# Layer 0 graph attention: denominator matmuls in groups of four source chunks, first adjacency tiles requested one block earlier

**Profile.** One profiled execution on the slowest core, in us unless ns is written; L12 is line 12 of the kernel. 1 busy time (PEld: TensorE's weight loads), 2 busy tenths in 40 slices (PEclk: granted clock), 3 DMA queues, 4 the chain that ended last, 5 costly groups with the idle time before them and its releaser, 6 DMA issues. The chain is left out here.

```text
span 4154.9 us, 38701 instructions
## 1 busy us (share of the span) xinstructions
PE 2308.5 (56%) x8603; PEld 1352.1 (33%) x8604; DVE 2707.5 (65%) x9650; ACT 838.8 (20%) x2176; POOL 2155.3 (52%) x2268
## 2 busy tenths in 40 slices
PE   8799469487799833453462453354344345345345
PEld 3333244236446422332231232232232223123124
DVE  7655332547324287777777777777777777777775
ACT  0265110010023111221121121121122122112112
POOL 0000110113200077777777777777777777777773
PEclk9899778659898966775775675676576577677567
DMA  4220114015431433333333333333333333333332
GB/s 150 85 81 31 47 54 165 9 38 165 125 129 42 137 97 102 103 102 102 102 103 102 101 103 103 103 104 102 101 102 103 102 103 104 102 103 102 103 102 62
DMA packets 179884, 402.46 MB, mean 97 GB/s; under 512 B 43707, under 2 KB 92867, under 8 KB 170948
## 3 DMA queue, kind: packets, MB, share of 16 engines
q0 software_dynamic: 103424, 279.19, 23.6%
q1 hardware_dynamic: 62404, 114.47, 8.1%
q10 hardware_dynamic: 13824, 6.30, 0.5%
HBM read 392.84 MB, written 6.95 MB: 96 GB/s over the span
## 5 line engine op out<-in xcount | busy, mean ns | idle before, releaser
L1757 POOL DMA_INDIRECT table_rows<-in_tables,row_i x2048 | 2020.0, 986 | 639.3 <-issue 623.1
L1908 DVE SCALAR_TENSOR_TENSOR kv<-table_rows,w,kv 128x256 f32<-128x256 f32 x1920 | 920.1, 479 | 604.8 <-DMA table_rows<-in_tables,row_i 604.5
L1786 PE MATMUL psum<-ident,kv 128*128 128x128 f32 x129 | 58.0, 449 | 1269.8 <-ACT ring L1845 1269.8
L1773 PE MATMUL psum<-ring 128*128 128x512 f32 (+3 forms) x656 | 471.0, 875 | 49.5 <-ACT ring L1849 49.5
L1786 PEld LDWEIGHTS psum<-ident,kv 128*128 128x128 f32 x129 | 22.8, 177 | 1297.0 <-issue 1205.4
L1803 PE MATMUL psum<-ring,kv 128*128 128x128 f32 x2238 | 298.0, 289 | 88.3 <-ACT ring L1856 75.3
L1844 ACT ACTIVATE ring<-psum,neg_m 128x1792 f32<-128x1792 f32 (+14 forms) x122 | 137.4, 1126 | 1023.9 <-DVE neg_m L2000 1023.7
L1803 PEld LDWEIGHTS psum<-ring,kv 128*128 128x128 f32 x2238 | 271.2, 198 | 124.9 <-ACT ring L1856 113.4
L1773 PEld LDWEIGHTS psum<-ring 128*128 128x128 f32 x656 | 183.8, 303 | 278.9 <-issue 190.3
L772 POOL MEMSET zero<- 128x2560 f32 x1 | 2.2, 2232 | 467.5 <-POOLq L155 467.5
L635 PE MATMUL psum<-a_pos,G_pos 128*128 128x512 f32 x384 | 183.0, 613 | 19.0 <-DVE m_neg L568 19.0
(11 more groups left out here) (532 smaller groups left out, 4393.2 us busy)
## 6 DMA issues: line engine op xcount, KB each, us to landing
ring<-in_adjT SPq DMA_DIRECT2D x80, 1024.0 KB, 4.9
table_rows<-in_tables,row_i POOLq DMA_INDIRECT x2048, 2.8
node_w<-in_fff_w SPq DMA_DIRECT2D x192, 64.0 KB, 2.1
node_w<-in_fff_w ACTq DMA_DIRECT2D x96, 64.0 KB, 2.0
node_w<-in_fff_w POOLq DMA_DIRECT2D x96, 64.0 KB, 2.3
ew<-in_moe_w SPq DMA_DIRECT2D x8, 514.0 KB, 3.9
l_ew<-in_l_ew SPq DMA_DIRECT2D x1, 1536.0 KB
h_scat<-zero SPq DMA_DIRECT2D x1, 1280.0 KB, 5.3
```

The costliest lines, as they stand in the source:

```text
L1757: pool.indirect_dma_start(rows[:, t % SLOTS, k, :], None, io["tables"], bass.IndirectOffsetOnAxis(ap=row_i[:, t % SLOTS, k:k + 1], axis=0) ...
L1773: ins = pe.matmul(bank[b][:, 0:w], tile(qT, t), kT[:, b * CW:b * CW + w], start=True, stop=True)
L1908: ins = dve.scalar_tensor_tensor(out=acc, in0=row, scalar=w, in1=acc, op0=ALU.mult, op1=ALU.add)
```

**Timings so far.**

| what | value |
|---|---|
| time, median of 3 (lowest to highest) | 4136.85 us (4135.53 to 4141.35) |
| span of the profiled execution, first to last instruction | 4154.9 us |
| first matmul of the attention loop | at 195.8 us |
| last bf16 matmul of the attention loop | at 406.8 us |
| TensorE busy, 195 to 245 us | 49.21 of 50 us, granted clock 0.96 |
| TensorE busy, 245 to 300 us | 53.57 of 55 us, granted clock 1.00 |
| VectorE and ScalarE busy, 245 to 300 us | 30.66 and 32.15 us |
| whole span: TensorE, VectorE, GpSimd busy | 56%, 65%, 52% |

**Computes.**

```python
hW = h @ W
hp = (node_adj > 0).astype(hW.dtype) @ hW
hm = (node_adj < 0).astype(hW.dtype) @ hW
e_plus = leaky_relu(concatenate([hp, hm], axis=1) @ a, 0.2)[:, 0]
e_minus = leaky_relu(concatenate([hm, hp], axis=1) @ a, 0.2)[:, 0]
att = where(edge_adj > 0, e_plus[None, :], NEG_INF)
att = where(edge_adj < 0, e_minus[None, :], att)
att = softmax(att, axis=1)
return att * edge_adj @ hW          # summed over 3 heads, divided by 3
```

**Change tried.** The sync engine requests four more transfers in the block of the first pass, so the first four tiles of the attention are asked for there. In the attention, the bf16 masks get eight buffers in place of three. The bf16 matmuls of four chunks are run together after the fp32 matmuls of the fourth, and count on a semaphore of their own, `den_mm`, on which VectorE waits before it writes a mask again and ScalarE before it copies the sums out. `used`, which frees `G` and the parts, is now raised by the last fp32 matmul of a chunk. The number and shapes of all operations stay.

```diff
--- before.py
+++ after.py
@@ -308,7 +308,7 @@
 
                     @block.sync
                     def _(sp):
-                        issue_a(sp, base + NT)
+                        issue_a(sp, base + NT + RING)
 
                     @block.vector
                     def _(dve):
@@ -502,8 +502,9 @@
             base = NT
             with ExitStack() as s5, nc.Block() as block:
                 NB = 3
+                GROUP = 4
                 a_part = [sb(f"a_{k}", [P, NB, CW], scope=s5) for k in ("pos", "neg")]
-                a_mask = [sb(f"m_{k}", [P, NB, CW], BF16, s5) for k in ("pos", "neg")]
+                a_mask = [sb(f"m_{k}", [P, 2 * GROUP, CW], BF16, s5) for k in ("pos", "neg")]
                 G = [sb(f"G_{k}", [P, NB, HEADS * P], scope=s5) for k in ("pos", "neg")]
                 den3 = sb("den3", [P, 4, HEADS], scope=s5)
                 rec_d = sb("rec_d", [P, HEADS, 4, P], scope=s5)
@@ -511,8 +512,8 @@
                 num = sb("num", [P, HEADS, CW], scope=s5)
                 rec = sb("rec", [P, CW], scope=s5)
                 d_turned, d_placed = sem("d_turned", s5), sem("d_placed", s5)
-                parts, G_ready, used, evac, spread, den_used, dstep, finished = (
-                    sem(k, s5) for k in ("parts", "G_ready", "used", "evac", "spread", "den_used", "dstep", "finished"))
+                parts, G_ready, used, den_mm, evac, spread, den_used, dstep, finished = (
+                    sem(k, s5) for k in ("parts", "G_ready", "used", "den_mm", "evac", "spread", "den_used", "dstep", "finished"))
 
                 @block.sync
                 def _(sp):
@@ -561,11 +562,13 @@
                                 link(dve.tensor_tensor(blk, blk, off_diag[:, :], ALU.mult))
                             if it >= NB:
                                 dve.wait_ge(used, it - NB + 1)
-                            s = it % NB
+                            if it % GROUP == 0 and it >= 2 * GROUP:
+                                dve.wait_ge(den_mm, it // GROUP - 1)
+                            s, m = it % NB, it % (2 * GROUP)
                             dve.tensor_scalar(a_part[0][:, s, :], a, 0.0, None, ALU.max)
                             dve.tensor_scalar(a_part[1][:, s, :], a, 0.0, None, ALU.min)
-                            dve.tensor_scalar(a_mask[0][:, s, :], a, 0.0, None, ALU.is_gt)
-                            ins = dve.tensor_scalar(a_mask[1][:, s, :], a, 0.0, None, ALU.is_lt)
+                            dve.tensor_scalar(a_mask[0][:, m, :], a, 0.0, None, ALU.is_gt)
+                            ins = dve.tensor_scalar(a_mask[1][:, m, :], a, 0.0, None, ALU.is_lt)
                             ins.then_inc(parts, 1)
                             it += 1
                             if j % 4 == 3:
@@ -581,7 +584,7 @@
                 @block.scalar
                 def _(act):
                     def drain(q):
-                        act.wait_ge(used, NT * (q + 1))
+                        act.wait_ge(den_mm, NT // GROUP * (q + 1))
                         if q >= 1:
                             act.wait_ge(finished, q)
                         b = 4 * (q % 2)
@@ -632,10 +635,15 @@
                                 for h in signs:
                                     first, last = (j == 0 and h == 0), (j == NT - 1 and h == signs[-1])
                                     for k in range(HEADS):
-                                        pe.matmul(bank[b + k][:, :], G[h][:, s, k * P:(k + 1) * P], a_part[h][:, s, :], start=first, stop=last)
-                                    ins = pe.matmul(bank[b + 3][0:9, :], g9[h][:, j, :], a_mask[h][:, s, :], start=first, stop=last)
+                                        ins = pe.matmul(bank[b + k][:, :], G[h][:, s, k * P:(k + 1) * P], a_part[h][:, s, :], start=first, stop=last)
                                 ins.then_inc(used, 1)
                                 it += 1
+                                if j % GROUP == GROUP - 1:
+                                    for i in range(j - GROUP + 1, j + 1):
+                                        for h in signs:
+                                            ins = pe.matmul(bank[b + 3][0:9, :], g9[h][:, i, :], a_mask[h][:, (q * NT + i) % (2 * GROUP), :],
+                                                            start=(i == 0 and h == 0), stop=(i == NT - 1 and h == signs[-1]))
+                                    ins.then_inc(den_mm, 1)
                                 if q >= 1 and j == 2:
                                     turn_den(q - 1)
                                 if q >= 1 and j == 5:
```

**Estimate beforehand.** The prediction took TensorE to bound the attention loop. Its terms, 14.9 us from grouping plus 5.8 us at the entrance minus 1.5 us given back, made 19 us less, 4118 us, between 4109 and 4130 us.

**Outcome.** About level: a run takes 0.34% less time than it did.

The kernel after takes 4122.84 us (median of 6 runs, 4120.13 to 4128.12) against 4138.32 us before, measured again beside it (median of 6, 4128.56 to 4141.35). The ratio is 0.9966, with a 95% interval of 0.9954 to 0.9977: 14 us less, between 9.5 and 19 us. Forecast were 19 us less. The profiled execution took 4128.12 us, its span is 4126.4 us.

What follows compares the result with a forecast made beforehand.

Steps and rivals of the forecast that it cites:

- TensorE bounds the loop, and an iteration has 0.31 us in it that go away with grouping: Attention loop: TensorE sets the pace, busy 97 to 98%; 0.31 us at 48 fewer places, 14.9 us less.
- The 0.31 us are the change from fp32 to bf16 and back: Attention iteration: the single bf16 matmul costs 0.52 us against 0.21 us in a run; the type change costs 0.31 us.
- The earlier request is worth 5.8 us, as the wait for the DMA is gone: Attention entrance: VectorE waits 5.87 us for the first chunk with TensorE idle behind it; nearly all, 5.8 us, is saved.
- 1.5 us are given back where TensorE waits for VectorE's masks: Three later attention blocks: TensorE arrives 0.5 us sooner and waits 0.5 us longer in each, 1.5 us.
- The clock as the way to the other side: Denser 180 us of the loop: clock granted at 0.85, not 1.00, costs 32 us, giving 4150 us; slower has chance 0.03.

**Why the prediction was right in direction and too large.**

The main cause of the measured outcome (4122.84 us against 4138.32 us) is that TensorE goes 48 times less from fp32 matmuls with 128 weight columns to the denominator matmul with nine and back. Each such place leaves a gap of 0.30 to 0.31 us, and the attention loop, from its first matmul to its last denominator matmul, fell from 211.0 to 199.0 us. The grouping alone took 11.7 us off this loop and gave a ratio of times of 0.9955; the earlier request alone gave 0.9996, no difference that can be measured.

**TensorE bounds the loop, and an iteration has 0.31 us in it that go away with grouping.** Right in mechanism, and nearly in size: four chunks last 11.45 us with one gap where they lasted 12.34 us with four (eight iterations before took 24.67 us), so each gap taken out gave 0.30 us. With groups of two the loop was 4.8 us longer, again 0.30 us for each of 16 more gaps.

**The 0.31 us are the change from fp32 to bf16 and back.** Wrong in its cause, without harm to the sum. With masks and denominator weights in fp32 the gap stayed (3.73 us for eight passes of 0.4286 us). With the bf16 weights padded from 9 to 128 columns it was gone (2.79 us in place of 3.09 us), though the data types still took turns. What costs is the number of weight columns, or of the PSUM rows that go with it: the narrow load starts 0.01 us before its matmul, the wide one 0.42 us before, under the matmul in front. The Trainium skill, on its page TensorEngine Tiling (Array Packing), Key Properties, states that a change of the tiling mode drains TensorE; the trace agrees if nine columns select a narrower mode than 128 do, with 0.31 us for the way there and back. No run here shows the mode itself.

**The earlier request is worth 5.8 us, as the wait for the DMA is gone.** This is the step that failed. The wait did go, but at the entrance, from VectorE's last operation before the attention to the first attention matmul, 2.9 us were won (8.8 to 5.9 us), since TensorE was held by a second thing as long: the jump into the branch without negative entries, 6.6 us beside the transfers, over within 0.3 us of the first masks. With the tiles requested earlier the jump takes 3.7 us and is the only bound. Without the branch the entrance was 3.0 us, 5.8 us less than before, which is the term as forecast; with the body that runs placed first it was 3.0 us too, and that branch took 89 ns. The page Runtime: NRT & Kernel Launch of the Trainium skill, Instruction fetch mechanics, says that a taken branch to a target outside the pages at hand makes the sequencer fetch it by DMA; the trace agrees: in each taken jump lies one 16 KB packet of kind "instruction", which starts 0.9 us into the jump with the DMA engines idle (3.5 to 3.8 us in all) and about 4 us into it beside the transfers (6.5 to 6.8 us), and there is none where the jump is gone. In the profile before, the wait is put down to the masks alone; the jump has a row of its own, on TensorE's sequencer.

**1.5 us are given back where TensorE waits for VectorE's masks.** Right: in each of the three later blocks the stretch from spreading the denominators to chunk 7 is set by VectorE and stayed near its length (7.2, 6.8 and 6.8 us before, 7.1, 6.7 and 6.7 us after), so the denominator matmul of chunk 6, about 0.5 us, came out of a wait and not out of the time. Two things were missing beside it. The small transposes of the denominators, whose weights have nine rows and 128 columns, used to stand behind a narrow matmul; now they stand between wide ones, with 0.21 us between the last wide pass and the first of them, 0.6 us over three blocks. And a gap taken out gave 0.30 us or a little less in place of 0.31 us, about 0.6 us over 48. A full block of 16 chunks (between two turns of the denominators) shows the balance: 309.56 to 362.96 us before, 297.01 to 347.60 us after, 2.8 us gained, where 12 gaps of 0.31 us make 3.7 us. Over the loop 14.9 - 12.0 = 2.9 us are given back, 1.4 us more than forecast.

**The clock as the way to the other side.** It was not granted lower in the dense loop: from 205 to 388 us it stayed at 1.00. Where it did count was at the start: TensorE comes out of its idle time at 1.2 GHz and reached 2.4 GHz 2.9 us after its first matmul with the whole change, but 5.8 us after it with the earlier request alone and 5.6 us with the branch removed, which cost 1.3 and 1.4 us. So even the 2.9 us of the entrance are not safe.

In sum 14.9 us in the trace and 14 us in the times, 9.5 to 19, against 19 us forecast: 2.9 us are missing at the entrance and 1.4 us in the loop.

**What to carry to other kernels.**

A gap beside a narrow matmul in a stream of wide ones belongs to the shape of its weights: run the narrow ones together, or pad their weights with zeros to full width. Here the padding took a wider buffer, one fill with zeros and a full output bank, and shortened the loop by 17 us against 12 us, though the two ratios of times (0.9968 and 0.9955) do not order them. Before a wait is counted as won, look for every other thing that ends at the same moment, the sequencer's own rows among them. A wait behind an `If` that is shown as "issue" can be the jump, and so can one with a name: with groups of two the same wait was put down to ScalarE's weights, which were written at 188.0 us, while the jump ended at 190.6 us and the first matmul began at 190.7 us. Where an engine is waited for, the body that runs can be put first, so that the branch is not taken; here that took 2.9 us off the entrance, the slow clock took half of it back, and one run of 4123.36 us shows no gain in the time.

**What the runs showed of the hardware.**

- A taken compare-and-branch of TensorE over a body with 512 matmuls in its text lasted 3.5 to 3.8 us with idle DMA engines and 6.5 to 6.8 us beside four 1 MB transfers; one not taken lasted 0.09 us. The page Advanced Engine Details and Errata of the Trainium skill, Control Flow Timing, gives about 108 ns for a compare-and-branch; the trace agrees roughly for the one not taken (89 ns), not for the taken ones.
- The taken jump fetches one 16 KB instruction packet by DMA. Its start moved from 0.9 us to about 4 us into the jump when the transfers filled the DMA engines; the rest of the jump lasted 2.4 to 3.0 us in every kernel.
- Between matmuls with 128 and with nine weight columns there are 0.30 to 0.31 us there and back, the same for bf16 and fp32; between fp32 and bf16 at 128 columns none (2.79 us for six passes at 0.4286 us and one at 0.21 us).
- A bf16 matmul of 512 columns takes 0.21 us with nine weight columns and with 128, so the padding itself costs TensorE nothing.
- The low clock at the start of the same loop cost between 1.4 and 2.8 us from one kernel to the next: the first 24 passes took 11.95 us after the change and 13.3 us with the branch removed, against 10.57 us at the full clock. What sets that moment was not tried.
